# Chunk order, copy issue and eviction order between two ray phases of a four-block convolution kernel

### What is the reference?

```python
x = x + _L0_conv_ref(_gn(x), ...)  # block one: inputs binarised to -1/+1, 3x3 convolution
x = x + _L1_conv_ref(_gn(x), ...)  # block two: 9 bilinear taps whose distance depends on a
                                   # predicted scale, each times a sigmoid mask (logits from a 3x3 convolution)
x = x + _L2_conv_ref(_gn(x), ...)  # block three: f = relu(conv_w x + b), then 5x5 and dilated
                                   # 3x3 depthwise filters made from the sample's mean, then fuse_w
x = x + _L3_conv_ref(_gn(x), ...)  # block four: a sampled 2-channel map gives one gate for x
```

### What does the change do?

Three edits. On TensorE the second chunk of block one is put ahead of the group moments of block two's output, and the fourth chunk ahead of the gate vector and the f convolution. The sixteen early copies are all issued by SyncE, where SyncE and ScalarE had issued eight each; the late copies stay eight and eight. On ScalarE the middle part of the first chunk's coefficients is evicted ahead of the fifth logit chunk.

```diff
 def copy_f(i, late):                       # SyncE
     sp.wait_ge(s_fz, i + 1)
     sp.wait_ge(s_fe, at(i, NCH, NCH if late else F_EARLY))
     shifted_copies(sp, 0, late)
+    if not late:
+        shifted_copies(sp, 1, False)
...
 # first_chunk, ScalarE
     high_parts(i, 0)
+    middle_parts(i, 0)
     logit_sum(i, 4)
-    middle_parts(i, 0)
     hats(i, 1)
...
 # block_three, ScalarE
-    if c + 1 in (F_EARLY, NCH):
+    if c + 1 == NCH:
         act.wait_ge(s_fe, at(i, NCH, c + 1))
-        shifted_copies(act, 1, c + 1 == NCH)
+        shifted_copies(act, 1, True)
...
 # between_rays, TensorE
-    order = [("one", 0), ("norm", 0), ("one", 1), ("one", 2), ("gate", 0), ("f", 0), ("f", 1),
-             ("f", 2), ("f", 3), ("one", 3), ("f", 4), ("f", 5), ("one", 4), ("f", 6), ("one", 5),
+    order = [("one", 0), ("one", 1), ("norm", 0), ("one", 2), ("one", 3), ("gate", 0), ("f", 0), ("f", 1),
+             ("f", 2), ("f", 3), ("f", 4), ("f", 5), ("one", 4), ("f", 6), ("one", 5),
              ("one", 6)]
```

### What does the profiler show before the change?

The page is one execution under the profiler, slowest core; times in us unless marked ns, Lnnn a source line. Parts: engine busy times, 40 slices in busy tenths (PEclk is TensorE's granted clock), DMA queues, the critical chain, the costliest instruction groups (busy, mean ns, idle before and its releaser), DMA issues. The chain is left out here.

```text
span 4365.3 us, 79686 instructions
## 1 busy us (share of the span) xinstructions
PE 3582.7 (82%) x31952; PEld 1494.0 (34%) x31952; DVE 3298.4 (76%) x4302; ACT 1317.3 (30%) x2222; POOL 1519.0 (35%) x995
## 2 busy tenths in 40 slices
PE   4999999999999999999999999999999973245313
PEld 2433333333333434343434343434343421122100
DVE  3969696969686878787878787878786853778874
ACT  1323131313141414141413141414141411445428
POOL 2626252525353535353535353535353300000000
PEclk9999999999999999999999999999999986677755
DMA  2020202020202020202020202020202027200119
GB/s 55 22 55 22 55 22 54 23 54 21 56 21 56 20 57 20 57 20 57 20 57 20 57 20 57 20 57 20 56 13 47 15 51 115 101 19 16 53 52 386
DMA packets 103406, 218.45 MB, mean 50 GB/s; under 512 B 46672, under 2 KB 84048, under 8 KB 95272
## 3 DMA queue, kind: packets, MB, share of 16 engines
q1 hardware_dynamic: 88733, 171.52, 14.7%
q10 hardware_dynamic: 14208, 41.00, 5.4%
HBM read 74.13 MB, written 60.87 MB: 31 GB/s over the span
## 5 line engine op out<-in xcount | busy, mean ns | idle before, releaser
L1060 DVE TENSOR_TENSOR prods<-pb,windows 128x896 f32<-128x896 f32 x1792 | 1832.6, 1081 | 172.0 <-PE pb L1298 168.5
L1320 PE MATMUL po<-prods,w 64*64 64x448 f32 x14784 | 1721.3, 536 | 8.2 <-ACT taken L788 7.4
L1298 PE MATMUL pb<-parts,sel_p 64*64 64x448 bf16 x7168 | 750.3, 366 | 82.5 <-DMA parts<-low 44.5
L650 POOL TENSOR_SCALAR x_bin<-x_in,bin_s,bin_t 64x784 bf16<-64x784 f32 x240 | 715.9, 2983 | 46.6 <-issue 46.6
L1320 PEld LDWEIGHTS po<-prods,w 64*64 64x64 f32 x14784 | 621.5, 133 | 321.9 <-issue 152.2
L1298 PEld LDWEIGHTS pb<-parts,sel_p 64*64 64x64 bf16 x7168 | 221.8, 105 | 907.3 <-DVE prods L1060 700.3
L788 ACT ACTIVATE taken<-po 64x448 f32<-64x448 f32 x224 | 120.7, 539 | 1065.6 <-PE po L1320 1064.3
L1395 PE MATMUL po<-prods,wdyn 128*64 128x448 f32 x1792 | 354.9, 546 | 20.7 <-DVE x_cur L1005 9.5
L659 POOL TENSOR_TENSOR rest<-hat 64x448 f32<-64x448 f32 x112 | 127.7, 1140 | 537.7 <-ACT hat L745 537.7
L1237 PE MATMUL po<-x_bin,w 128*64 128x448 bf16 x2880 | 285.7, 354 | 0.0
L629 POOL TENSOR_TENSOR rstd<-var_eps,neg_half 128x1 f32<-128x1 f32 (+1 forms) x49 | 29.3, 599 | 689.9 <-DVE var_eps L921 687.9
(11 more groups left out here) (184 smaller groups left out, 4188.4 us busy)
## 6 DMA issues: line engine op xcount, KB each, us to landing
x_in<-in_x SPq DMA_DIRECT2D x112, 224.0 KB, 2.7
x_scratch<-x_cur SPq DMA_DIRECT2D x16, 1568.0 KB, 5.1
out<-y SPq DMA_DIRECT2D x16, 1568.0 KB, 17.4
front<-x_scratch SPq DMA_DIRECT2D x12, 1568.0 KB, 12.8
prods<-windows ACTq DMA_DIRECT2D x128, 97.5 KB, 7.8
prods<-windows SPq DMA_DIRECT2D x128, 97.5 KB, 8.1
parts<-high SPq DMA_DIRECT2D x448, 14.0 KB, 1.8
parts<-mid SPq DMA_DIRECT2D x448, 14.0 KB, 1.8
```

The costliest lines, as they stand in the source:

```text
L650: nc.gpsimd.tensor_scalar(x_bin[n][copy * C:(copy + 1) * C, 1 + r:1 + r + H // 4, 1 - copy:1 - copy + W], chunk3(x_ins[i % 2][q, :])[:, r: ...
L1060: v.tensor_tensor(duo_slots(c, t).rearrange("p h (r c) -> p h r c", c=W), pb2[(i * BC + c * NDUO + t) % 2][:, :, 0:CH] .rearrange("p h (r ...
L1298: last = mm(bank(i, n, place(t, half))[s * C:(s + 1) * C, :], sel_p[rows_of, 8 * s + t % 8, :], parts[number % 2][rows_of, t // 8, :], sta ...
L1320: last = mm(po[s != half][half * C:(half + 1) * C, 0:CH], w1[rows_of, k, :], at_q, start=q == half, stop=q == NGROUPS - 1)
```

### How long did it take before?

| what | value |
|---|---|
| median of 3 runs | 4365.95 us (4357.55 to 4366.8) |
| profiled execution, its own time | 4367.03 us |
| profiled execution, span | 4365.3 us, mean granted clock 0.916 |
| TensorE (PE) busy | 3582.7 us, 82% |
| VectorE (DVE) busy | 3298.4 us, 76% |
| ScalarE (ACT) busy | 1317.3 us, 30% |
| GpSimd (POOL) busy | 1519.0 us, 35% |

### What was predicted before the run?

It took TensorE's order as the bound until the f convolution, then the later of TensorE and the early copies. +2.6 and -4 us gave -1.4 us for each of 15 stretches, -21 us: 4345 us, range 4292 to 4405.

### Did it help?

New time over old: 1.0048, so close to no change.

The changed kernel took 4381.85 us (median of nine runs, 4373.44 to 4394.28) beside 4362.74 us for the kernel before (nine runs, 4357.55 to 4372.5): a ratio of 1.0048, 95% interval 1.0034 to 1.0063, slower by half a per cent. The profiled span went from 4365.3 to 4380.1 us.

What follows compares the result with a forecast made beforehand.

Steps and rivals of the forecast that it cites:

- The copies start 1 us earlier: Before block three: with a fourth block-one chunk ahead of f, copies of f were to start 1 us earlier.
- The early copies are complete 17 to 18 us after their start: Before block three: sixteen early copies were to take 17 to 18 us again, so block three begins about where it did.
- The serial issue: Early copies: SyncE took 6.8 us for eight issues, so about 14 us was expected for sixteen.
- The forecast's way to the slower side: Early copies land 3 us later, half clock still costs 3: +2 us a pair, 4396 us; chance of slower 0.34.
- TensorE idles some 5 us and falls to half clock: Ahead of block three: TensorE was to idle some 5 us, its first chunk then taking about 3 us more than 3.25.
- Sum of this part: Stretch up to block three and its first chunk: about +2.6 us a pair in total.
- Parts: End of the stretch: middle part evicted earlier, first broadcast 2.4 us earlier, less half clock behind it; -4 us a pair.
- Both terms: End of the stretch: the 2.59 us wait vanishes, and mostly the half clock behind it, about 1.6 us more.
- Fifteen stretches and nothing else: Whole kernel: net -1.4 us for each of 15 stretches between ray phases, -21 us.

### Why the prediction missed

The forecast was 4345 us, a gain, from +2.6 us a pair in the first part of the stretch between two ray phases (up to block three's start and its first chunk) and -4 us in the last part (the first broadcast of the next ray phase). The kernel took 4381.85 us.

**The main cause** of the loss is that two edits, neither of which cost time in total without the other, work against each other. Block three waits for copies of f that DMA moves: sixteen early ones before its first chunk, sixteen late ones before its fourth. In the changed kernel the sixteen early copies stood in one queue, SyncE's. ScalarE, free of its eight, evicted the last f chunks sooner, and the new chunk order let TensorE make them sooner; together this brought ScalarE's late copies forward from 11.2 to 6.7 us behind the first early copy. With all early copies on SyncE but the old chunk order it was 9.7 us, with the new order but the early copies on two engines 11.9 us. The late copies took DMA time from early copies that the first chunk waits for. The total rate hardly changed (142 GB/s against 145 in the pair shown); what changed was whose bytes went first: 0.94 MB of late copies had moved by the start of block three, against 0.47 MB. On average block three began 21.4 us after the first copy instead of 17.3.

Holding ScalarE's late copies back until the early ones had landed brought the kernel from 4381.85 to 4304.61 us; putting the early copies back on two queues brought it to 4305.68 us. SyncE's sixteen issues in the old chunk order left the total as it was (ratio 0.9999), though in the last pair, where the late copies followed after 3.3 us, the early ones took 22.5 us there too.

The Trainium skill, in "DMA: Bandwidth & Descriptors", section "Queues, rings and completion order", says that each DMA engine takes turns between the queues that have work for it. By that rule a late copy in a second queue need not wait behind early ones of the first, and the trace agrees: 0.74 MB of ScalarE's late copies had moved while early ones were still outstanding.

Step by step:

- **The copies start 1 us earlier.** Right, 1.4 us: 21.40 to 19.98 us after the eviction. The idle time around the group moments of block two's output and the slow block-one chunk behind it are gone.
- **The early copies are complete 17 to 18 us after their start, so block three begins where it did.** This is the step that failed. It named the sharing of DMA engines, and gave it no time. It was 21.4 us, 4.1 more than before, so block three began 2.7 us later (38.70 to 41.38 us after the eviction). The forecast had ScalarE's late copies some 3 us earlier; they came 5.9 us earlier (32.6 to 26.7 us after the eviction), when half of the early bytes had moved (0.97 of 2.03 MB in the pair shown). The serial issue, which it put at about 14 us, was not what held them: the sixteen issues took 12.3 us, and 10.8 us with the late copies held. The forecast's way to the slower side, copies landing 3 us later with the half clock on top, is what happened, though it put that at 4396 us: it charged 3 us for each, where 2.7 and 1.9 us were measured.
- **TensorE idles some 5 us and falls to half clock, 3 us.** The mechanism was right. The wait was 8.6 us and the first chunk took 5.95 instead of 3.25 us in one pair; over fourteen pairs the wait was 9.0 us on average and the chunk 5.2 us; from the start of block three to the first logit chunk the mean grew by 1.9 us (23.08 to 25.02), less than the 3 that were charged.
- **Sum of this part +2.6 us.** It was +4.6: 2.7 from the start, 1.9 from the clock.
- **Parts -4 us a pair.** Right: 4.2 us (30.46 to 26.25), and with this edit alone the kernel took 4313.08 us, 54 us less than the kernel before timed beside it (4367.41). Both terms went: the wait fell from 2.59 to 0.26 us, and the logit chunk behind it from 4.69 to 2.48 us.
- **Fifteen stretches and nothing else.** The last pair was left out. It has no block one between its copies and block three, so the copies' delay stood bare: block three began 5.0 us later (36.17 to 41.15).

With the measured terms the sum is +0.4 us a stretch, and the first and last pairs make up the rest of the span's 14.8 us.

Freeing TensorE earlier, by itself, gave no gain beyond the noise in any run. With the late copies held, block three began 1.95 us before its old time (36.75 against 38.70 us), yet the first logit chunk came only 0.08 us earlier: the wait ahead of block three, 3.47 us in the pair shown, brought the lower clock and took the gain back.

### What carries over to other kernels?

When a transfer's completion starts the next stage, ask which other transfers can be in flight with it and in which queue. Here early copies that stood ahead of the late ones in both queues landed in about 17 us, with the late copies close behind. Early copies in one queue were open to late ones in another, and the time at which those were issued decided: issued 3.3, 6.7, 9.7 or 16.5 us behind the first early copy, they went with 22.5, 21.2, 16.7 and 16.5 us until the early ones had landed. Work moved forward on one engine also moves forward what it triggers, so price two edits together where one changes the order of transfers and the other their timing. In this kernel the one edit that took a whole engine's wait off the chain (the middle part, 54 us) carried all the gain that any run showed beyond doubt.

### What did the runs show of the hardware?

- One issuing queue alone moved the early copies at 150 GB/s over 15.7 us, as fast as two queues together ahead of block three (141 to 149 GB/s), so there a second issuing engine brought no bandwidth. Right behind, with both queues moving late copies, a stretch of 5.4 us had 172 GB/s.
- A wait of TensorE of 2.37 us ahead of block three left the next chunk at full clock (3.25 us). A wait of 3.47 us was followed by a granted clock of 0.68 over 5.4 us (4.93 us), one of 8.61 us by 0.53 over 5.9 us (5.95 us). Over the first fifteen pairs of the kernels, every chunk behind a wait of up to 2.45 us took 3.25 us at most. Chunks behind waits of 3.31 to 4.84 us took 4.80 to 6.03 us, and chunks behind waits of 8.07 to 9.70 us took 4.67 to 6.10 us, so among these a longer wait was no dearer. Elsewhere a wait of 2.59 us was followed by 0.50 over 5.5 us (the first broadcast of the kernel before), so the length of the wait alone does not tell the clock behind it. The windows of two kernels follow, first the one in which SyncE's sixteen early issues were the only edit, then the changed kernel with the late copies held (stretch: its us, busy us of PE, PEld, DVE, ACT, POOL, PEclk, DMA share, GB/s):

```profile
3347.30:3350.50 3.20, 3.20 (x17) 1.24 (x17) 0.00 (x0) 0.00 (x0) 0.00 (x0) 1.00 1.07 148
```

```profile
3295.20:3300.60 5.40, 5.18 (x20) 2.20 (x20) 0.22 (x1) 0.00 (x0) 0.00 (x0) 0.68 1.03 172
```

So a few microseconds saved on an engine that then waits for a transfer can come back as a slower clock.
